# An output projection that also centres, and the gating's exponential as a power on GpSimd

**Profiler page.** How to read it: one execution, slowest core, us unless ns; L and a number is a source line. 1 busy time by engine, 2 the same in 40 slices (tenths; PEclk the granted TensorE clock), 3 DMA queues, 4 the chain that set the end, 5 groups by cost and what they waited for, 6 DMA issues and landing times.

```text
span 240.5 us, 2757 instructions; the slowest of 8 cores (235.6 to 240.5 us)
## 1 busy us (share of the span) xinstructions
PE 188.2 (78%) x790; PEld 86.2 (36%) x790; DVE 198.3 (82%) x274; ACT 166.3 (69%) x285; POOL 120.0 (50%) x52
## 2 busy tenths in 40 slices
PE   0899987288593997948796398589698978999993
PEld 0456432044251532414222043143124524355633
DVE  0573799999995999999999999999969999903551
ACT  2226999998895299999564998575298733654731
POOL 0010000998555665976677776655709975350000
PEclk9999999769977699787779959858769999999999
DMA  5950169903996664697069249119960600024000
GB/s 104 259 151 0 36 144 193 189 17 76 159 205 140 137 119 129 141 196 163 0 143 214 44 55 199 36 17 163 213 120 2 130 0 1 4 40 122 0 16 19
DMA packets 18873, 24.63 MB, mean 102 GB/s; under 512 B 2430, under 2 KB 18218, under 8 KB 18858
## 3 DMA queue, kind: packets, MB, share of 16 engines
q1 hardware_dynamic: 18714, 24.42, 49.9%
q10 hardware_dynamic: 144, 0.03, 0.1%
HBM read 22.29 MB, written 2.15 MB: 102 GB/s over the span
## 4 chain that ended last, share of the span: by engine, by line
PE 32%; DVE 28%; issue 17%; ACT 13%; DMA 7%; SPq 1%; DVEq 0%; ACTq 0%
PE ps_job L528 19%; DVE states L1015 15%; DVE ps_b L1001 9%; PE ps_b L528 7%; PE ps_du L528 6%; DMA bcrep<-bc_scratch 5%; ACT L709 3%; ACT dec L838 3%; ACT dec L771 3%; DMA w_average<-in_average 2%; DVE x_or_prod L927 1%; ACT sq L746 1%; SPq L479 1%; DVE yz L1026 1%; ACT delta L715 0%
## 5 line engine op out<-in xcount | busy, mean ns | idle before, releaser
L1082 POOL TENSOR_TENSOR states<-states,bcrep 128x1500 f32<-128x1500 f32 (+1 forms) x32 | 106.1, 3320 | 72.7 <-DVE states L1015 44.1
L1015 DVE TENSOR_TENSOR_SCAN states<-dec,ps_b 128x750 f32<-128x750 f32 x64 | 106.9, 1702 | 0.0
L838 ACT ACTIVATE dec<-drep,decay 128x374 f32<-128x374 f32 x112 | 57.5, 595 | 7.2 <-DMA drep<-delta_scratch 7.1
L1001 DVE TENSOR_TENSOR ps_b<-ps_du,bcrep 128x750 f32<-128x750 f32 x64 | 57.3, 933 | 5.6 <-DMA bcrep<-bc_scratch 2.9
L709 ACT ACT_TABLE_LOAD x36 | 46.2, 1283 | 1.3 <-PEq L1101 0.7
L528 PE MATMUL ps_du<-du,w_sel_d 128*128 128x375 f32 x64 | 32.6, 608 | 10.4 <-DVE ps_b L1001 10.3
L528 PE MATMUL ps_job<-eun,w_w 128*128 128x375 f32 x54 | 23.0, 528 | 3.1 <-DVE eun L915 1.2
L715 ACT ACTIVATE hidden<-ps_job,w_cols 128x375 f32<-128x375 f32 x27 | 14.7, 571 | 13.7 <-PE ps_job L528 13.5
L528 PE MATMUL ps_job<-states,w_sum_n 128*32 128x375 f32 x256 | 23.7, 514 | 0.1
L528 PEld LDWEIGHTS ps_du<-du,w_sel_d 128*128 128x128 f32 x64 | 13.3, 234 | 27.1 <-issue 25.0
L528 PE MATMUL ps_b<-w_average 128*128 128x128 f32 (+1 forms) x38 | 11.4, 435 | 7.2 <-DMA w_average<-in_average 7.2
(11 more groups left out here) (135 smaller groups left out, 213.4 us busy)
## 6 DMA issues: line engine op xcount, KB each, us to landing
bcrep<-bc_scratch SPq DMA_DIRECT2D x28, 375.0 KB, 8.5
drep<-delta_scratch SPq DMA_DIRECT2D x28, 187.5 KB, 4.7
spread_w<-bc_scratch SPq DMA_DIRECT2D x6, 375.0 KB, 6.5
delta_scratch<-delta SPq DMA_DIRECT2D x7, 187.5 KB, 2.6
x_or_prod<-in_x SPq DMA_DIRECT2D x2, 375.0 KB, 5.8
bcrep<-bc_scratch SPq DMA_DIRECT2D x4, 187.5 KB, 4.1
w_w<-in_w SPq DMA_DIRECT2D x1, 512.0 KB, 6.3
bc_scratch<-bc SPq DMA_DIRECT2D x8, 46.9 KB, 2.7
```

The lines of the kernel that those rows point to most:

```text
L838: ins = act.activation(dec[:, step % DEC_SLOTS, k * T + 1:k * T + T], drep[:, n % 2, g, seg(r)], ACT.Exp, scale=decay[:, 1, at:at + 1])
L1001: v.tensor_tensor(ps_b[:, part].rearrange("p (a b) -> p a b", b=T), ps_du[:, step % 2, 0:T].unsqueeze(1).to_broadcast([P, NG // 2, T]), bc ...
L1015: v.tensor_tensor_scan(states[:, step % ST_SLOTS].rearrange(flat)[:, part][:, order], dec[:, step % DEC_SLOTS, r + i * half:r + i * half + ...
L1082: g.tensor_tensor(states[:, step % ST_SLOTS, part], states[:, step % ST_SLOTS, part], bcrep[:, n % 2, 1, part], ALU.mult)\
```

**Timings so far.**

| what | value |
|---|---|
| time, median of 3 | 242.13 us (241.96 to 242.79) |
| profiled execution, its own time | 242.32 us |
| its span on the slowest core | 240.5 us |
| VectorE (DVE) busy | 198.3 us, 82% |
| TensorE (PE) busy | 188.2 us, 78% |
| ScalarE (ACT) busy | 166.3 us, 69%, of it 36 table loads, 46.2 us |
| GpSimd (POOL) busy | 120.0 us, 50% |
| chain that ended last | PE 32%, DVE 28%, issue 17%, ACT 13%, DMA 7% |
| mean granted clock of TensorE, 8 cores | 0.880 to 0.905 of full speed |

**Reference program.**

```python
h = tok(x)                                 # strided depthwise conv, norm over the clip, PReLU
h = h + attn(_layernorm(h, axis=-1))       # mamba block forwards and backwards, mean of the two
h = h + ffn(_layernorm(h, axis=-1))        # 8 experts, top 2 by softmax
...
# attn, for each direction:
h = jnp.exp(dt_t[:, :, None] * A) * h + (dt_t * u_t)[:, :, None] * B_t[:, None, :]
y = jnp.einsum('bdn,bn->bd', h, C_t)
...
y = (y + x * D) * jax.nn.silu(z)
return y @ out_w.T
...
return (fwd + bwd) * 0.5
# ffn:
logits = xf @ gate_w + gate_b
probs = jax.nn.softmax(logits, axis=-1)
top2_vals, top2_idx = jax.lax.top_k(probs, 2)
...
h = jax.nn.gelu(xf @ w1 + bb1, approximate=False)
y = h @ w2 + bb2
acc + we[:, None] * y
```

**Change tried.** The projection ("out") no longer writes h with its clip's 64 rows: its weights are made once (job "wo", from out_w and a matrix that is identity in one block and centring in the other), so that one bank gets the sum itself in the clip's rows and the centred sum in the other 64. ScalarE squares and copies this bank; the jobs "ecen" on TensorE and "add" on ScalarE are gone. Matrices for z, the experts and the gate read all 128 rows, some of them zero, and eun has two buffers. The gating's exponential is `e ** probs` on GpSimd in place of ScalarE's Exp and its table. All lists of orders are new, with 15 warming products ahead of the steps in place of 19.

```diff
 elif kind == "out":
-    mm(to[rows, 0:T], w["ident"][rows, rows], h[rows, n // 2], start=True, stop=False)
-    pe.wait_ge(wo_halved, 1)
+    mm(to[:, 0:T], w["plain_or_centred"][rows], h[rows, n // 2], start=True, stop=False)
+    wait_taken(pe, ("wo",))
+    both = slice(n % 2, n % 2 + 2)
     for r in range(2):
         wait_taken(pe, ("sum", 2 * n + r))
-        m = mm(to[rows, 0:T], w["wo"][:, r], yz[:, r], start=False, stop=(r == 1))
-elif kind == "ecen":
-    wait_taken(pe, ("out", n))
-    m = mm(to[:, 0:T], w["twin"][:, n % 2], h[:, n // 2], start=True, stop=True)
+        m = mm(to[:, 0:T], wo[:, r, both].rearrange("p a b -> p (a b)"), yz[:, r], start=False, stop=(r == 1))
+elif kind == "wo":                                     # TensorE
+    wait_loaded(pe, "out_w", "plain_or_centred", "ident")
+    for r in range(2):
+        mm(to[:, 3 * CH * r:3 * CH * r + P], w["out_w"][:, r], w["plain_or_centred"][0:CH], start=True, stop=True)
+        m = mm(to[:, 3 * CH * r + P:3 * CH * r + 3 * CH], w["out_w"][:, r], w["ident"][0:CH, 0:CH],
+               start=True, stop=True)
...
-elif kind == "add":                                    # ScalarE
-    act.activation(h[rows, n // 2], bank(job)[rows, 0:T], ACT.Copy).then_inc(taken(job), 1)
-elif kind == "ecen":
+elif kind == "out":
     act.activation(sq[:, 0, 0:T], bank(entry)[:, 0:T], ACT.Square).then_inc(esq_ready, 1)
-    take(entry, cen[:, 0, 0:T])
+    if n > 1:
+        act.wait_ge(gathered, 3 * n - 3)
+    take(entry, cen[:, n % 2, 0:T])
...
-elif kind == "exps":                                   # ScalarE
-    table(NATURAL)
-    act.activation(probs[:], probs[:], ACT.Exp).then_inc(exps_ready, 1)
+elif kind == "exps":                                   # GpSimd
+    g.wait_ge(base_ready, 1)
+    g.wait_ge(gating, GATING_OPS * n + 4)
+    g.tensor_tensor(probs[:], base_e[:].unsqueeze(2).to_broadcast([CT, CHUNKS, EXPERTS]), probs[:], ALU.pow)\
+     .then_inc(exps_ready, 1)
...
-    rows, at = slice(CH * r, CH * r + CH), PAD - SHIFT * r
-    m = mm(to[:, 0:T], w["wz"][rows, r], un[rows, c, at:at + T], start=True, stop=True)
+    m = mm(to[:, 0:T], w["wz"][:, r], un[:, c, PAD:PAD + T], start=True, stop=True)
...
 BEFORE = {
-    'pe': [('warm', 84), ('warm', 53), ('warm', 2), ('warm', 28), ('warm', 4), ('mean', 0), ('warm', 89), ('gvar', 0),
-        ('warm', 15), ('wdt',), ('warm', 80), ('warm', 74), ('warm', 59), ('warm', 69), ('cen', 0), ('warm', 55),
+    'pe': [('warm', 283), ('warm', 89), ('warm', 131), ('warm', 307), ('warm', 102), ('warm', 250), ('mean', 0),
+        ('warm', 297), ('warm', 287), ('gvar', 0), ('warm', 224), ('wdt',), ('warm', 117), ('warm', 281), ('cen', 0),
...
-DMAS = [('load', 'w2'), ('load', 'w1'), ('write delta', 1), ('read delta', 1), ('write bc', 1), ('write bc', 0),
-    ('read bc', 0), ('read bc', 1), ('write delta', 2), ('write bc', 2), ('read delta', 2), ('write delta', 3),
-    ('read bc', 2), ('read delta', 3), ('write bc', 3), ('read bc', 3), ('write bc', 4), ('write delta', 4),
+DMAS = [('load', 'w1'), ('write delta', 1), ('write bc', 0), ('write bc', 1), ('read delta', 1), ('read bc', 0),
+    ('read bc', 1), ('write delta', 2), ('write bc', 2), ('read delta', 2), ('read bc', 2), ('write delta', 3),
+    ('write bc', 3), ('read delta', 3), ('read bc', 3), ('write delta', 4), ('load', 'w2'), ('write bc', 4),
...
 BESIDE (tail of ScalarE's list)
-        31: [('hid', 2, 3), ('hid', 2, 1), ('hid', 2, 6), ('hid', 2, 4), ('exps', 2), ('hid', 2, 5), ('trans', 2),
-            ('add', 3), ('hid', 2, 7), ('ecen', 3), ('hid', 2, 0), ('evar', 3), ('result', 1), ('exps', 3),
+        31: [('hid', 1, 6), ('hid', 1, 5), ('hid', 2, 2), ('hid', 2, 6), ('hid', 2, 3), ('hid', 2, 1), ('hid', 2, 5),
+            ('trans', 2), ('hid', 2, 4), ('hid', 2, 0), ('out', 3), ('evar', 3), ('hid', 2, 7), ('result', 1),
```

More of the change, by code:

```diff
@@ L14 @@
+import math
 from contextlib import ExitStack
@@ L67 @@
 BEFORE = {
-    'pe': [('warm', 84), ('warm', 53), ('warm', 2), ('warm', 28), ('warm', 4), ('mean', 0), ('warm', 89), ('gvar', 0),
-        ('warm', 15), ('wdt',), ('warm', 80), ('warm', 74), ('warm', 59), ('warm', 69), ('cen', 0), ('warm', 55),
-        ('var', 0), ('warm', 91), ('warm', 25), ('warm', 76), ('mean', 1), ('warm', 77), ('warm', 12), ('gvar', 1),
-        ('warm', 87), ('x', 0), ('x', 1), ('brep', 0), ('brep', 1), ('dt', 0), ('dt', 1), ('warm', 85), ('brep', 2),
-        ('spread', 0), ('brep', 3), ('spread', 1), ('du', 0), ('bc', 0), ('spread', 2)],
-    'act': [('conv', 0), ('conv', 1), ('gvar', 0), ('cen', 0), ('wdt',), ('var', 0), ('gvar', 1), ('x', 0), ('x', 1),
[L74 to L78, removed]
+    'pe': [('warm', 283), ('warm', 89), ('warm', 131), ('warm', 307), ('warm', 102), ('warm', 250), ('mean', 0),
+        ('warm', 297), ('warm', 287), ('gvar', 0), ('warm', 224), ('wdt',), ('warm', 117), ('warm', 281), ('cen', 0),
+        ('warm', 93), ('warm', 115), ('warm', 129), ('var', 0), ('warm', 125), ('mean', 1)],
+    'act': [('conv', 0), ('conv', 1), ('gvar', 0), ('cen', 0), ('wdt',), ('var', 0), ('gvar', 1), ('x', 0), ('x', 1),
+        ('dt', 0), ('dt', 1), ('bc', 0), ('spread', 0), ('spread', 2), ('spread', 1), ('cen', 1), ('var', 1),
+        ('spread', 3)],
+    'pool': [],
+    'dve': [('conv', 0), ('mean', 0), ('conv_w', 1), ('conv_w', 0), ('prelu', 0), ('conv', 1), ('un', 0), ('mean', 1),
+        ('prelu', 1), ('brep', 0), ('du', 0), ('du', 1), ('brep', 1), ('brep', 2), ('brep', 3)],
 }
@@ L81 @@
     'pe': {
[L82 to L113, removed]
+        0: [('gvar', 1), ('x', 0), ('x', 1), ('brep', 0), ('dt', 0), ('dt', 1), ('bc', 0), ('brep', 1), ('brep', 2),
+            ('brep', 3), ('spread', 0), ('du', 0), ('du', 1), ('spread', 2), ('spread', 1), ('spread', 3), ('cen', 1),
+            ('var', 1)],
@@ new lines @@
+        2: [('x', 2), ('z', 0), ('x', 3)],
+        4: [('dt', 2), ('cen', 2), ('bc', 1), ('cen', 3), ('dt', 3), ('z', 2), ('var', 2)],
+        6: [('sum', 0)],
+        8: [('var', 3), ('z', 5)],
+        9: [('x', 5), ('sum', 1), ('z', 1), ('x', 6)],
+        10: [('x', 4), ('x', 7), ('wo',)],
+        11: [('bc', 2), ('z', 4), ('dt', 4)],
+        12: [('bc', 3), ('dt', 5), ('dt', 7), ('out', 0)],
+        13: [('evar', 0), ('sum', 2)],
+        15: [('logit', 0), ('z', 3), ('dt', 6)],
+        16: [('z', 6), ('hid', 0, 2)],
@@ new lines @@
+        17: [('hid', 0, 6), ('sum', 3), ('hid', 0, 5)],
+        19: [('hid', 0, 1), ('out', 1)],
+        20: [('hid', 0, 7), ('evar', 1)],
+        21: [('sum', 4), ('hid', 0, 4)],
+        23: [('z', 7), ('logit', 1)],
+        24: [('hid', 0, 0), ('hid', 0, 3), ('trans', 0), ('sum', 5)],
+        25: [('exp', 0, 2), ('exp', 0, 3)],
+        27: [('exp', 0, 0), ('exp', 0, 1), ('hid', 1, 1), ('out', 2), ('hid', 1, 3)],
+        28: [('hid', 1, 0), ('hid', 1, 2), ('base', 0), ('hid', 1, 4), ('trans', 1)],
@@ new lines @@
+        29: [('hid', 1, 7), ('sum', 6)],
+        30: [('evar', 2), ('hid', 1, 6)],
+        31: [('exp', 1, 1), ('exp', 1, 0), ('hid', 1, 5), ('exp', 1, 3), ('hid', 2, 2), ('hid', 2, 6), ('hid', 2, 3),
+            ('logit', 2), ('hid', 2, 1), ('exp', 1, 2), ('late',), ('hid', 2, 5), ('sum', 7), ('trans', 2),
+            ('hid', 2, 4), ('hid', 2, 0), ('out', 3), ('hid', 2, 7), ('base', 1), ('evar', 3), ('exp', 2, 1),
+            ('exp', 2, 0), ('exp', 2, 2), ('logit', 3), ('hid', 3, 1), ('hid', 3, 0), ('hid', 3, 4), ('hid', 3, 2),
+            ('hid', 3, 3), ('hid', 3, 5), ('exp', 2, 3), ('trans', 3), ('base', 2), ('spr', 3, 1), ('spr', 3, 0),
+            ('hid', 3, 6), ('exp', 3, 0), ('exp', 3, 1), ('spr', 3, 2), ('exp', 3, 2), ('hid', 3, 7), ('spr', 3, 3),
+            ('exp', 3, 3), ('base', 3)],
@@ L114 @@
     },
     'act': {
-        0: [('z', 0), ('half wo',), ('x', 2)],
-        2: [('cen', 2), ('cen', 3)],
[3 rows of a table removed]
[L121 to L129, removed]
@@ new lines @@
+        12: [('evar', 0)],
+        13: [('dt', 6), ('z', 6), ('z', 3), ('hid', 0, 6), ('hid', 0, 2)],
+        18: [('hid', 0, 5), ('hid', 0, 1), ('out', 1), ('hid', 0, 7), ('evar', 1)],
+        20: [('hid', 0, 4)],
+        21: [('z', 7), ('hid', 0, 0), ('trans', 0), ('hid', 0, 3)],
+        28: [('hid', 1, 1), ('hid', 1, 3), ('out', 2), ('hid', 1, 0), ('hid', 1, 2), ('hid', 1, 4), ('result', 0)],
+        29: [('trans', 1), ('hid', 1, 7), ('evar', 2)],
+        31: [('hid', 1, 6), ('hid', 1, 5), ('hid', 2, 2), ('hid', 2, 6), ('hid', 2, 3), ('hid', 2, 1), ('hid', 2, 5),
+            ('trans', 2), ('hid', 2, 4), ('hid', 2, 0), ('out', 3), ('evar', 3), ('hid', 2, 7), ('result', 1),
+            ('hid', 3, 1), ('hid', 3, 4), ('hid', 3, 0), ('trans', 3), ('hid', 3, 2), ('hid', 3, 5), ('hid', 3, 3),
+            ('spr', 3, 1), ('hid', 3, 6), ('spr', 3, 0), ('result', 2), ('spr', 3, 2), ('hid', 3, 7), ('spr', 3, 3),
@@ L142 @@
     'pool': {
[L143 to L150, removed]
+        2: [('skip', 1), ('skip', 0), ('du', 2)],
+        6: [('du', 3)],
```

(132 more changed lines are left out.)

28 lines of the change are left out of this document (11 added, 17 removed), and 8 rows, old and new, of the table BESIDE.

**Predicted.** VectorE was taken to bound the kernel where the scans run, leaving gains only in head, waits and tail. Sum: 242.1 - 1.0 (means) - 1.5 (B and C) - 1.5 (tail) + 0.5 (power) = 238.6 us, range 234.5 to 242.0.

**Outcome.** Slower: a run takes 4.6% more time than it did.

The changed kernel took 252.64 us (median of 4, 252.38 to 253.86), the kernel before 242.05 us beside it: the ratio is 1.0455, with a 95% interval of 1.0405 to 1.0505. It is slower by 11 us, and outside the range that was forecast. In a few executions the cores of one die ran longer at a lower clock: the medians in this text include them, the ratios leave them out.

A forecast was written before the change was run, and what follows sets the result against it.

The forecast's parts named there:

- I charge 0.5 us: Gating in the tail: the power on GpSimd, which had no row, costs 0.5 us, other products being ready for TensorE.
- a pessimistic case: Gating's power: should GpSimd want 2 us more than ScalarE's 0.22 us exponential, the third clip's gating is late.
- a risk of the head: Head: fewer and narrower warming products might let the clock fall; part of the slower side, chance of over 0.3% slower 0.13.
- the worst case: Clock falling in head or new mid-kernel VectorE waits: 5 us against 4.0 won, ending near 243.5 us; slower chance 0.13.
- The tail's saving: Tail after the last scan: joined projection drops add, centring and their hand-overs between projection and square, saving 1.5 us.
- Head and waits: Head and VectorE's few waits: 1.0 us saved on the mean products and 1.5 us on replicated B and C.
- the means: VectorE's two waits for mean products, 1.6 us, behind warming products: fewer warming products ahead save 1.0 us.
- replicated B and C: VectorE's one 2.9 us wait for these rows: an earlier read in the queue saves 1.5 us of it.
- The middle: Stretch of the scans: VectorE busy all 30.00 us from 90 to 120 us, so ScalarE's saved work gains nothing there.

**Why the prediction was wrong.**

**The main cause of the outcome: the power on GpSimd, in the tail.** The forecast was 238.6 us and the kernel took 252.64 us. With nothing changed but the operator, a multiply for the power, it took 239.83 us, 1.2 us from the forecast. With the power for the last two clips alone it took 249.53 us, with the power for the first two alone 240.76 us. A power over 125 x 24 elements held GpSimd for 4.17 us, the multiply of the same tile for 0.226 us.

**The step that failed** is the term "I charge 0.5 us" for the power. The prediction said rightly that no row of the kernel before had its price, then took 2 us as a pessimistic case and held that other products would be ready for TensorE meanwhile. Both parts were wrong. One power is 4.17 us, about 18 times the multiply's 0.226 us and ScalarE's 0.22 us. The Trainium skill has in "GPSIMD Engine Reference", under "Elementwise — side-by-side cycle accounting", 4497 ns for an add over 2048 columns, an estimate of 0.05 us for 24 columns beside the fixed part; this case's trace agrees, as GpSimd's multiply by C took 1.77 us over 750 columns and 3.36 us over 1500, 2.1 ns per column and so 0.05 us for 24, with some 0.2 us fixed. The multiply of the gating's tile is in keeping with that at 0.226 us, and the power shows that the arithmetic of the operator, not the size of the tile, can set the time. And TensorE did run dry, since VectorE takes its work in order and stood for 3.7 and 2.7 us at the sum of the powers, with the gate and the expert sums behind it. Charged were 0.5 us; with the multiply in its place the kernel is 12.8 us faster.

**A second loss hung on the first.** With the power for the last two clips alone, TensorE had on core 5 0.13 us of work in 3 us while the third clip's power ran, and 1.85 us in 4 us during the fourth's. Its granted clock then was 0.50, half speed or 1.2 GHz, for about 3 and about 10 us; a stretch of the same products took 9.52 us where it took 5.77 us with the multiply. Of the 10.8 us by which that core's tail is longer 5.5 us are waits and 5.2 us half clock. Where the second stretch was short too the tail was 42.7 to 42.9 us instead of 44.9 to 45.2 us. In the changed kernel it is the same: 43.5 to 45.2 us on cores 0 to 2, which had a stretch of about 10 us at 0.50 each, and 41.0 to 41.3 us on cores 3, 6 and 7, which had one of about 3 us each; cores 4 and 5, at 0.81 around a short one, had 44.2 and 44.0 us. The prediction had the clock only as a risk of the head, and 5 us as the size of the worst case.

**The tail's saving: the hand-over went, the tail did not get shorter.** Forecast were 1.5 us, for the hand-over through the add and the centring. In the kernel with the multiply, projection start to square took 1.57 us (207.97 to 209.54 on core 1) where it took 3.04 us: 1.47 us saved, as forecast. But its tail is 34.2 us against 33.2 us before, so this term of the sum failed as well, by 2.5 us. Its list puts two expert products (0.90 and 0.79 us) between the transposed weights and the last clip's projection, where the kernel before had none, and the square comes 7.9 us after the last scan instead of 7.4. Two more stand behind the last gating: from the first product that spreads its weights to the last fold are 7.46 us (223.23 to 230.69 on core 5), and were 6.54 us (228.57 to 235.11). With the joined projection in the lists of before, and the exponential on ScalarE, the square came sooner, 6.6 us after the last scan on core 0, but the tail was 34.1 us there too: behind the last logits VectorE first stood 0.94 us for a product, which it did not before. No run with the joined projection has a shorter tail than the kernel before.

**Head and waits: the sum near, its parts not.** Forecast were 1.0 us for the means and 1.5 us for replicated B and C. With the multiply the scans ended 3.5 us sooner than before (201.2 us against 204.7 us, medians of the cores). The waits for the means fell from 1.0 to 2.2 us to 0.5 to 1.0 us, but the first scan started only 0.4 us sooner (31.4 us against 31.8 us). The wait for replicated B and C, 2.9 us on the core that was read, was 0.85 us as the median of the cores, and was in none with the multiply. The waits for the first replicated products fell from 2.7 to 0.9 us on most cores, which the forecast did not name. That the kernel with the multiply came within 1.2 us of the forecast is therefore in part luck: a saving of 1.8 us that was not in the sum stood against a tail that failed to give its 1.5 us.

**The middle.** The prediction held that nothing given back to ScalarE counts while VectorE is busy without a break. The trace agrees: ScalarE is busy 6.0 us less in the changed kernel (160.3 against 166.3 us), and VectorE 28.82 of 30 us between 90 and 120 us. What it missed is that GpSimd is not free beside the scans either. There too a power of 4.19 us stood ahead of a product of delta and u, and TensorE waited for that, on core 4 of the changed kernel:

```profile
124.34 4.19 POOL L1082 TENSOR_TENSOR probs<-base_e,probs 125x24 f32<-125x24 f32 x1 [1.79 <-DVE probs L977]
128.50 0.98 POOL L1092 TENSOR_TENSOR du<-delta,xs 128x375 f32<-128x375 f32 x1
...
129.53 1.62 PE L538 MATMUL ps_du<-du,w_sel_d 128*128 128x375 f32 x2 [4.31 <-POOL du L1092]
```

The clock was 0.50 from 129.5 to 139 us there. Measured by itself, with the power for the first two clips only, this cost 0.8 us of time, no more than the uncertainty; the scans ended 1.4 us later (202.6 us against 201.2 us). VectorE's wait of 4.2 us at 160 us on core 4, for which the profile names no cause, comes with it: with the power for the first two clips alone four cores had it, 1.4 to 2.3 us at 156 to 158 us, and with the multiply, or the power for the last two clips alone, none had more than 0.5 us. By what chain the power at 124 us leads to it was not traced.

**Do the wide reads lower the clock?** The prediction did not ask, and they do not: with the joined projection and the wide reads, but the old orders and no power, the cores' mean clocks were 0.876 to 0.906, before 0.880 to 0.905. With the new orders and the multiply they were 0.872 to 0.897, with the power 0.795 to 0.873.

**What to carry to other kernels.**

Before an operation moves to an idle engine, get its duration there from a row for that very operator; the duration of another operator on the same tile says nothing, and an engine with 50% of its time free can still stand in the chain for the whole length of one slow instruction. Price such a wait in the stretch where the bounding engine is TensorE with more than its own length: what it idles it may pay again at half clock (here 5.5 us of waits and 5.2 us at half clock). And to judge a step of a change that brings new orders, replace one operator by a cheap one of the same shape and leave the lists alone; moving entries between lists made two of these runs hard to read.
